# Level matmuls of gated linear attention over 64 rows, two heads in the two halves of the array

**Profiler page.** How to read it: one execution, slowest core, us unless ns; L and a number is a source line. 1 busy time by engine, 2 the same in 40 slices (tenths; PEclk the granted TensorE clock), 3 DMA queues, 4 the chain that set the end, 5 groups by cost and what they waited for, 6 DMA issues and landing times.

```text
span 1195.4 us, 17447 instructions
## 1 busy us (share of the span) xinstructions
PE 1128.3 (94%) x6016; PEld 963.6 (81%) x6016; DVE 752.7 (63%) x1312; ACT 450.1 (38%) x726; POOL 273.6 (23%) x335
## 2 busy tenths in 40 slices
PE   7989899898989899859999999999999999999997
PEld 4878797887878787747888888888888888888886
DVE  7788888888889888836345264373463552633634
ACT  3262636354544536324124143251151331422411
POOL 4735364545545463520000000000000000000000
PEclk9989989898989898979999999999999999999999
DMA  7084202020101101241000000000000000000000
GB/s 271 14 306 152 68 0 83 0 62 22 54 30 39 45 30 36 58 195 72 1 1 18 1 1 18 0 15 2 0 18 0 0 18 0 0 18 0 18 1 19
DMA packets 16846, 50.24 MB, mean 42 GB/s; under 512 B 1568, under 2 KB 10288, under 8 KB 16048
## 3 DMA queue, kind: packets, MB, share of 16 engines
q1 hardware_dynamic: 16816, 49.83, 12.0%
HBM read 45.63 MB, written 15.73 MB: 51 GB/s over the span
## 4 chain that ended last, share of the span: by engine, by line
PE 70%; DVE 18%; issue 6%; ACT 4%; POOL 0%; DVEq 0%; DMA 0%; ACTq 0%; SPq 0%; POOLq 0%
PE ps L596 48%; PE ps L383 8%; PE ps L433 6%; PE ps L674 4%; DVE att L953 3%; DVE q L917 2%; DVE state L1035 2%; DVE x_lo L909 1%; PE ps L441 1%; DVE q L932 1%; DVE x L1004 1%; DVE small L1021 1%; DVE x_hi L907 1%; ACT gl L698 1%; ACT ex L724 1%
## 5 line engine op out<-in xcount | busy, mean ns | idle before, releaser
L857 ACT ACTIVATE hf<-ps,scales 128x512 f32<-128x512 f32 x128 | 88.3, 690 | 342.4 <-PE ps L596 342.3
L596 PE MATMUL ps<-ha_hi,wh1r 128*128 128x512 f32 x512 | 200.1, 391 | 0.0
L596 PE MATMUL ps<-ha_lo,wh1r 128*128 128x512 f32 x512 | 199.3, 389 | 0.0
L596 PE MATMUL ps<-hb_lo,wh2r 128*128 128x512 f32 x512 | 199.2, 389 | 0.0
L596 PE MATMUL ps<-hb_hi,wh2r 128*128 128x512 f32 x512 | 199.2, 389 | 0.0
L433 PE MATMUL ps<-q,k 128*128 128x128 f32 x896 | 128.0, 297 | 30.6 <-DVE q L917 22.1
L433 PEld LDWEIGHTS ps<-q,k 128*128 128x128 f32 x896 | 121.4, 210 | 42.7 <-DVE q L917 24.4
L1157 DVE CAST ha_hi<-hf 128x512 fp32r<-128x512 f32 x64 | 27.3, 427 | 158.3 <-ACT hf L857 158.3
L1307 POOL COPY xcur<-x 128x1024 f32 (+1 forms) x7 | 7.3, 1042 | 513.7 <-DVE x L1004 513.7
L596 PEld LDWEIGHTS ps<-ha_hi,wh1r 128*128 128x128 f32 x512 | 96.1, 188 | 22.7 <-issue 2.0
L596 PEld LDWEIGHTS ps<-hb_lo,wh2r 128*128 128x128 f32 x512 | 96.1, 188 | 19.9
(11 more groups left out here) (139 smaller groups left out, 2219.5 us busy)
## 6 DMA issues: line engine op xcount, KB each, us to landing
stage<-dw SPq DMA_DIRECT2D x32, 352.0 KB, 3.1
dw<-in_wh SPq DMA_DIRECT2D x2, 4096.0 KB, 28.1
xs<-in_xT SPq DMA_DIRECT2D x8, 512.0 KB, 3.8
xtok<-in_x SPq DMA_DIRECT2D x8, 512.0 KB, 3.6
wh1r<-dw SPq DMA_DIRECT2D x1, 4096.0 KB, 12.5
wh2r<-dw SPq DMA_DIRECT2D x1, 4096.0 KB, 13.4
out<-x SPq DMA_DIRECT2D x7, 512.0 KB, 2.9
dw<-in_w SPq DMA_DIRECT2D x1, 3072.0 KB, 14.2
```

Of the source, the lines that this page charges most:

```text
L596: last = nc.tensor.matmul(dst, as_is(w[:, c, m * P:(m + 1) * P]), as_is(half[:, c, :]), start=c == 0 and half is h_hi, stop=c == n - 1 and ...
L857: nc.scalar.activation(hf[:, m % 2, :], ps[:, m % 4, :], ACT.Gelu, scale=scales[:, layer + 1, m:m + 1]).then_inc(gelu_done, 1)
```

**Old kernel.**

- median of 3 runs: 1199.4 us
- span of the profiled execution: 1195.4 us
- busy share PE / PEld / DVE / ACT / POOL: 94% / 81% / 63% / 38% / 23%
- L433 level matmuls: 896 records, 128.0 us busy, mean 297 ns
- L433 weight loads: 896 records, 121.4 us busy, mean 210 ns
- stretch 326 to 372 us: PE, DVE, POOL busy; clock: 42.63, 38.23, 23.23 of 46 us; 0.89
- stretch 700 to 1195 us (feed-forward): PE, DVE busy; clock: 488.79, 232.17 of 495 us; 1.00

**Computes.**

```python
def _gla_scan(q, k, v, g):
    S0 = jnp.zeros((q.shape[-1], v.shape[-1]), q.dtype)
    def step(S, inp):
        qt, kt, vt, gt = inp
        S = jnp.exp(gt)[:, None] * S + kt[:, None] * vt[None, :]
        return (S, qt @ S)
    return jax.lax.scan(step, S0, (q, k, v, g))[1]
...
q = (x @ Wq).reshape(b, t, H, HK).transpose(0, 2, 1, 3) * scale      # k, v alike
g = jax.nn.log_sigmoid(x @ gk_w1 @ gk_w2 + gk_b) / GATE_NORM
o = jax.vmap(jax.vmap(_gla_scan))(q, k, v, g)
o = o * jax.lax.rsqrt(jnp.mean(o * o, axis=-1, keepdims=True) + EPS) * rms_w
x = _layernorm(x + (o * silu(x @ Wg)) @ Wo)
...
h = silu(lin(x, w1)) * lin(x, w2)
h = gelu(lin(h, h1)); h = gelu(lin(h, h2))
x = _layernorm(x + lin(h, w3))
```

**Modification.** q2 loses its slots and its zeros: the two heads of a pair lie in the two halves of the partitions, as in q. A level has 16 matmuls of 64 rows and 64 columns in place of 8 of 128 rows and 128 columns; the head in the lower rows writes to one bank, the one in the upper rows to the other. A level now waits once for all queries, keys and copies. VectorE raises all queries in one operation; GpSimd raises the keys alone, in one operation. The product of queries and state, with the pair's two states side by side, is one matmul of 256 columns. The memset of q2 goes, and the counts of the semaphores follow.

```diff
@@ -53,8 +53,8 @@
 MC = HID // P
 EPS = 1e-5
 GATE_NORM = 16.0
-NQ = 1 + LEVELS
-NL = HP * LEVELS
+NQ = HP + LEVELS
+NL = 2 * LEVELS
 NG = 15
 N123 = 2 * KC * HID + MC * D
 NH = MC * HID
...
@@ -141,7 +141,7 @@
         ex = a_("ex", [P, G, C])
         qk = ex
         tot = a_("tot", [P, G, C])
-        q2 = a_("q2", [P, G, 2, C])
+        q2 = a_("q2", [P, G, C])
         att = a_("att", [P, G, 2, C])
         state = a_("state", [P, G, 2, HV])
         vg = a_("vg", [P, 2 * B * DV])
...
@@ -418,21 +418,21 @@
 
 
                 s = 1 << l
-                for hp in range(HP):
-                    pe.wait_ge(q_ready[hp], t * NQ + l + 1)
-                    if l == 0:
-                        pe.wait_ge(g_out, t * NG + 7)
-                        if not first:
-                            pe.wait_ge(st_out, t * B - 1 + hp)
-                    else:
-                        pe.wait_ge(k_ready, t * NL + HP * (l - 1) + hp + 1)
-                        pe.wait_ge(lev_out, t * NL + HP * (l - 1) + hp + 1)
-                    for b in range(B):
-                        g = hp * B + b
-                        right = q2[:, g, :, :].rearrange("p h (n s) -> p h n s", s=2 * s)[:, :, :, s:2 * s]
-                        last = nc.tensor.matmul(ps[:, bank_s[hp], b * C:(b + 1) * C], k[:, g, :], right,
+                pe.wait_ge(q_ready, t * NQ + HP + l)
+                if l == 0:
+                    pe.wait_ge(g_out, t * NG + 7)
+                    if not first:
+                        pe.wait_ge(st_out, t * B)
+                else:
+                    pe.wait_ge(k_ready, t * LEVELS + l)
+                    pe.wait_ge(lev_out, t * NL + 2 * l)
+                for g in range(G):
+                    for par in range(2):
+                        rows = slice(par * HK, (par + 1) * HK)
+                        right = q2[rows, g, :].rearrange("p (n s) -> p n s", s=2 * s)[:, :, s:2 * s]
+                        last = nc.tensor.matmul(ps[:, bank_s[par], g * 64:(g + 1) * 64], k[rows, g, :], right,
                                                 start=True, stop=True)
-                    last.then_inc(lev_done, 1)
+                last.then_inc(lev_done, 1)
 
             def diag(t):
 
...
@@ -487,12 +486,12 @@
                     pe.wait_ge(o_out, t * B + b - 1)
                 for hp in range(HP):
                     g = hp * B + b
+                    nc.tensor.matmul(ps[:, bank_o[b % 2], hp * 2 * HV:(hp + 1) * 2 * HV], q2[:, g, :],
+                                     state[:, g, :, :].rearrange("p h n -> p (h n)"), start=True, stop=False)
                     for par in range(2):
                         h = 2 * hp + par
-                        dst = ps[:, bank_o[b % 2], h * HV:(h + 1) * HV]
-                        nc.tensor.matmul(dst, q2[:, g, par, :], state[:, g, par, :], start=True, stop=False)
-                        last = nc.tensor.matmul(dst, att[:, g, par, :], v[:, b, h * HV:(h + 1) * HV],
-                                                start=False, stop=True)
+                        last = nc.tensor.matmul(ps[:, bank_o[b % 2], h * HV:(h + 1) * HV], att[:, g, par, :],
+                                                v[:, b, h * HV:(h + 1) * HV], start=False, stop=par == 1)
                 last.then_inc(o_done, 1)
 
             def new_state(t, b):
...
@@ -912,48 +911,38 @@
 
                 dve.wait_ge(g_out, n_q)
                 dve.wait_ge(decay_ready, t + 1)
-                for par in range(2):
-                    rows, gs = slice(par * HK, (par + 1) * HK), slice(hp * B, (hp + 1) * B)
-                    op = nc.vector.tensor_tensor(q2[rows, gs, par, :], q[rows, gs, :], decay[rows, gs, :],
-                                                 ALU.mult)
-                op.then_inc(q_ready[hp], 1)
+                gs = slice(hp * B, (hp + 1) * B)
+                nc.vector.tensor_tensor(q2[:, gs, :], q[:, gs, :], decay[:, gs, :], ALU.mult).then_inc(q_ready, 1)
 
             def raise_q(t, l):
 
                 s = 1 << l
                 n = C // (2 * s)
-                dve.wait_ge(q_ready[0], t * NQ + l + 1)
+                dve.wait_ge(q_ready, t * NQ + HP + l)
                 if l:
                     dve.wait_ge(tot_ready, t * LEVELS + l)
-                for par in range(2):
-                    rows, gs = slice(par * HK, (par + 1) * HK), slice(0, B)
-                    left = total(l)[rows, gs].rearrange("p g (n two) -> p g n two", two=2)[:, :, :, 0:1]
-                    right = q2[rows, gs, par, :].rearrange("p g (n s) -> p g n s", s=2 * s)[:, :, :, s:2 * s]
-                    op = nc.vector.tensor_tensor(right, right, left.to_broadcast([HK, B, n, s]), ALU.mult)
-                op.then_inc(q_ready[0], 1)
+                left = total(l).rearrange("p g (n two) -> p g n two", two=2)[:, :, :, 0:1]
+                right = q2[:].rearrange("p g (n s) -> p g n s", s=2 * s)[:, :, :, s:2 * s]
+                nc.vector.tensor_tensor(right, right, left.to_broadcast([P, G, n, s]), ALU.mult).then_inc(q_ready, 1)
 
             def level(t, l, first=False):
 
                 s = 1 << l
                 n = C // (2 * s)
-                for hp in range(HP):
-                    gs = slice(hp * B, (hp + 1) * B)
-
-                    wait = dve.wait_ge if hp == 0 else lambda semaphore, count: wait_alone(dve, semaphore, count)
-                    wait(lev_done, t * NL + HP * l + hp + 1)
-                    if l or hp or not first:
-                        wait(lev_out, t * NL + HP * l + hp)
-                    if l == 1 and hp == 0:
-                        dve.wait_ge(diag_out, t + 1)
-                    if hp == 0:
-                        raise_q(t, l)
-                    dst = att[:, gs, :, :].rearrange("p g h (n s) -> p (g h) n s", s=2 * s)[:, :, :, s:2 * s]
-                    src = ps[:, bank_s[hp], :].rearrange("p (g n s) -> p g n s", n=n, s=s)
+                dve.wait_ge(lev_done, t * LEVELS + l + 1)
+                if l or not first:
+                    dve.wait_ge(lev_out, t * NL + 2 * l)
+                if l == 1:
+                    dve.wait_ge(diag_out, t + 1)
+                raise_q(t, l)
+                for par in range(2):
+                    dst = att[:, :, par, :].rearrange("p g (n s) -> p g n s", s=2 * s)[:, :, :, s:2 * s]
+                    src = ps[:, bank_s[par], :].rearrange("p (g n s) -> p g n s", n=n, s=s)
                     msk = masks[:, l, :].bitcast(I32).rearrange("p (o n s) -> p o n s", o=1, s=s)
-                    nc.vector.copy_predicated(dst, msk.to_broadcast([P, 2 * B, n, s]), src).then_inc(lev_out, 1)
+                    nc.vector.copy_predicated(dst, msk.to_broadcast([P, G, n, s]), src).then_inc(lev_out, 1)
 
             def diagonal(t):
-                dve.wait_ge(lev_out, t * NL + HP)
+                dve.wait_ge(lev_out, t * NL + 2)
                 wait_alone(dve, diag_done, t + 1)
                 src = ps[:, bank_x, 0:2 * G].rearrange("p (g o) -> p g o", o=1)
                 msk = ident.bitcast(I32).rearrange("p (o c) -> p o c", o=1)
...
@@ -1256,29 +1244,18 @@
 
                 s = 1 << l
                 n = C // (2 * s)
+                pool.wait_ge(lev_done, t * LEVELS + l + 1)
+                if l:
+                    pool.wait_ge(tot_ready, t * LEVELS + l)
+                    pool.wait_ge(k_ready, t * LEVELS + l)
+                else:
+                    pool.wait_ge(qk_ready, t + 1)
+                if last and l == LEVELS - 1:
+                    return
                 halves = total(l).rearrange("p g (n two) -> p g n two", two=2)
                 k_left = k[:].rearrange("p g (n s) -> p g n s", s=2 * s)[:, :, :, 0:s]
-                for hp in range(HP):
-                    gs = slice(hp * B, (hp + 1) * B)
-                    pool.wait_ge(lev_done, t * NL + HP * l + hp + 1)
-                    if l:
-                        pool.wait_ge(tot_ready, t * LEVELS + l)
-                    else:
-                        pool.wait_ge(qk_ready, t + 1)
-                    if hp == 1:
-                        pool.wait_ge(q_ready[1], t * NQ + l + 1)
-                        for par in range(2):
-                            q_right = q2[:, gs, par, :].rearrange("p g (n s) -> p g n s", s=2 * s)[:, :, :, s:2 * s]
-                            op = nc.gpsimd.tensor_tensor(q_right, q_right,
-                                                         halves[:, gs, :, 0:1].to_broadcast([P, B, n, s]), ALU.mult)
-                        op.then_inc(q_ready[1], 1)
-                    if last and l == LEVELS - 1:
-                        continue
-                    if l:
-                        pool.wait_ge(k_ready, t * NL + HP * (l - 1) + hp + 1)
-                    nc.gpsimd.tensor_tensor(k_left[:, gs], k_left[:, gs],
-                                            halves[:, gs, :, 1:2].to_broadcast([P, B, n, s]),
-                                            ALU.mult).then_inc(k_ready, 1)
```

(14 more changed lines are left out.)

**Outcome.** Change in run time: +3.3%.

The changed kernel takes 1237.8 us (median of 4 executions, 1231.7 to 1246.85) against 1199.6 us before: ratio 1.0333, 95% interval 1.0299 to 1.0366, so it is slower by 3.3%, 38 us.

The account below looks back on a forecast made before the run. TensorE was taken to bound the changed stretch, each level record costing a weight load; 1199 us + 17 for imperfectly overlapping halves - 2 at the query start gave about 1214 us, range 1165 to 1295.

Parts of the forecast that it names:

- the two halves work side by side, with a loss of some 0.3 us per level: Level matmuls: loads and streams of both array halves mostly overlap, losing some 0.3 us per level: +17 us.
- the sum itself: Whole kernel: 1199 us before, +17 for the level matmuls, -2 for the query start, about 1214 us.
- The direction, slower: Whole kernel: the change makes it slower, chance 0.53.
- VectorE loses 16 us at the start of the queries and the raises stay equal: VectorE's query work: two 0.97 us operations per tile go, 16 us over the kernel; raises stay about equal.
- the wait saved at the tile's start is lost again: Level 0: 1.9 us saved and 1.6 us of lost head start nearly cancel, leaving perhaps 2 us over the kernel.
- The 46.5 us that the prediction read as this wait: TensorE before the levels: it waits 46.5 us for the query start, so VectorE's saving there can count.
- The way to the faster side: Level matmuls: two half records fit one 64-column stream, level 0.85 us, 48 us off, 1151 us; faster by over 0.5%: 0.33.

**Why the prediction was wrong in its size.**

- **The main cause is the granted clock under the small matmuls.** With the level matmuls alone put back to 8 of 128 rows and 128 columns, and every other part of the change kept, the kernel took 1195.1 us against 1237.8, and its time at the low clock of 1.2 GHz fell from 173 to 31 us (91 in the kernel before). At the high clock a level lasts nearly as long either way, 1.93 and 1.81 us, but with 32 records of 64 columns in place of 16 of 128 the clock falls more often and stays low for longer: 20 us in a tile, where it was 10 before the change. With 128 columns in each of the 32 records, still over half the rows, a level lasted as long (1.98 us) and the median was 1211.4 us, in half of the executions 1193.6 to 1208.6. What the clock costs by itself showed in the changed kernel with filler products ahead of level 0: one tile with 4 us at the low clock took 64.5 us, the next, the same work with 20 us at it, 70.7. The Trainium skill, "TensorE: Matmul & The Clock Gate", What's actually happening, has the clock follow the recent activity of the array, between those same two levels; the windows here show 0.50 and 1.00 and agree on the levels. In the 20 us at 0.50 TensorE was busy for 19.35, so this wasn't a stretch of idleness. Why the clock falls in one tile and not in the next is not shown.
- **How the 43 us add up,** as an estimate. 142 us more at half speed cost at most 71 us, where TensorE has work throughout; levels of 1.93 in place of 1.81 us (full size in the same waits) cost 56 x 0.12 = 7 us. Against that, a slower TensorE waits less for VectorE before the levels, 36.6 in place of 63.4 us, which gives back 27. The estimate, 51 us, is 8 above the measured 43.
- **That the two halves work side by side, with a loss of some 0.3 us per level:** right. Their overlap was left open between 1.7 and 3.4 us per level. A level took 1.93 us at the high clock, 0.23 over the 1.70 of before, 13 us over 56 levels for the 17 forecast. With the same 64 columns over all 128 rows, where no half is free for the other head, a level took 3.5 us and the kernel 1368.1.
- **The step that failed** is the sum itself, 1199 + 17 - 2 = 1214 us: it priced each level by its time at a fixed clock, and left the low stretch as long as it had been. It read both clock levels from the timeline, 3.27 and 1.70 us, and never asked what the change does to the time spent in each. Of the 38 us lost, where 15 were forecast, the longer levels explain 13; the missing term, 82 us more at the low clock and so at most 41 us of time, is the larger part. The direction, slower, was right, and the time lay in the range only since the range was wide for another reason.
- **That VectorE loses 16 us at the start of the queries and the raises stay equal:** missed in size, twice. The start took 24.8 us in place of 34.1, 9 us less. In one tile the first pair of heads took 0.69 us in place of 1.39, but the second, which runs beside GpSimd's product of queries and keys, 2.50 in place of 2.52; the forecast had priced both by one mean. The raises took 78.2 us in place of 68.6. VectorE's busy time per tile stayed at 55 us.
- **That the wait saved at the tile's start is lost again:** right in the net, and in another place. TensorE's matmuls waited 17.6 us for the started queries in place of 22.1, and 18.9 us for the copies of the level before in place of 8.1, as a level now waits for both copies. The 46.5 us that the prediction read as this wait were twice too many: they add the idle time of the weight loads, 24.4 us, to the 22.1 us of the matmuls. Together with the rest of the change the waits cost nothing measurable: the kernel with full-size matmuls in the changed waits took 0.9979 [0.9959, 0.9999] of the time before.
- **The way to the faster side, a level in 0.85 us, if a load isn't what bounds a record:** it didn't happen. With the halves alternating, 64 and 128 columns took 2.00 and 2.06 us per level, so the columns were not the bound there; the loads, 32 of 128 columns each, two at a time, are the reading that fits.

**To carry to other kernels.**

Before matmuls are cut into smaller ones, ask whether TensorE's clock is high around them and what keeps it there: a piece that costs the same time but streams less may bring the low clock on everything behind it, and waits that cost next to nothing beside full-size matmuls then often end at 1.2 GHz. Read the granted clock by stretches before and after, and put a sum by durations beside it. Splitting rows between two halves gained nothing here, where the weight load bounds: it doubled the loads, and the side-by-side work only paid for them (1.93 against 1.81 us per level).

**What was not expected of the hardware.**

- Half-row f32 matmuls on alternating halves of the array overlapped their weight loads: 32 records in 1.93 us (0.06 us each), against 3.5 us (0.11 us each) with whole rows and the same columns.
- A wait of 2.5 us ahead of a level of full size brought the low clock in three of seven tiles, for 3.4 us each; ahead of a small level 2, with levels 0 and 1 of full size, in all seven, for 3.4 or 6.8 us. With the wait at level 0 filled (0.26 us left), the clock still fell for some 20 us in one tile, and for only 4 us in the next one.
- Over 64 or 128 partitions VectorE's product of 512 columns took the same 0.69 us; beside GpSimd's product of queries and keys it took 2.50 us.
- The kernel with full-size matmuls in the changed waits had less low clock (31 us) than the kernel before (91 us), though TensorE waited more. It differs from before in the waits, in streaming contiguous columns, in queries without zeros and in the wider product of queries and state; no run tells these apart.
